# A four-layer graph network: unused 512-column bf16 products between TensorE's stages in the first layer and in the adding walk

### Which function is being tuned?

```python
edge_index = jnp.stack([src, dst])
h = jnp.maximum(_layernorm(x, axis=-1), 0.0)
x = x + _L0_gnn_ref(h, edge_index, ...)          # attention over the edges of each node
h = jnp.maximum(_layernorm(x, axis=-1), 0.0)
x = x + _L1_gnn_ref(h, src, dst, edge_weight, 12500)   # weighted sum of neighbours
h = jnp.maximum(_layernorm(x, axis=-1), 0.0)
x = x + _L2_gnn_ref(h, edge_attr_16, src, dst, ...)    # an MLP on every edge, softmax, sum
h = jnp.maximum(_layernorm(x, axis=-1), 0.0)
x = x + _L3_gnn_ref(h, edge_index, edge_weight, ...)

def _L0_gnn_ref(x, edge_index, W_l, W_r, att, bias):
    ...
    e = jax.nn.leaky_relu(x_l[src] + x_r[dst], NEG_SLOPE) @ att
    e_max = jax.ops.segment_max(e, dst, num_segments=N)
    e_exp = jnp.exp(e - e_max[dst])
    denom = jax.ops.segment_sum(e_exp, dst, num_segments=N)
    alpha = e_exp / denom[dst]
    out = jax.ops.segment_sum(alpha[:, None] * x_l[src], dst, num_segments=N)
    return out + bias

def _L1_gnn_ref(x, row, col, value, size):
    gathered = value[:, None] * x[col]
    return jax.ops.segment_sum(gathered, row, num_segments=size)
```

### Which lines change?

A helper multiplies the bf16 identity by a 512-column bf16 operand into a PSUM bank; nothing reads the result. It runs twice ahead of the waits of `sums` and twice ahead of those of `turn_logits` in the first layer, into bank 7, and once in each segment of the adding walk, into the bank that the segment's sums then start anew. There the wait for the bank comes ahead of the wait for the one-hot rows.

```diff
+def keep_warm(pe, k, bank, count):
+
+    moving = k.iotab[:].unsqueeze(1).broadcast_to([P, G, P])
+    for _ in range(count):
+        pe.matmul(bank.rearrange("p (g n) -> p g n", g=G), k.identb[:], moving, start=True, stop=True, skip_group_check=True)
...
             def sums(g):
 
+                if not mlp:
+                    keep_warm(pe, k, bank[7], 2)
                 pe.wait_ge(s.ones_set, 1)
...
             def turn_logits(g):
+                if not mlp:
+                    keep_warm(pe, k, bank[7], 2)
                 after(pe, s.eh_done, g.c + 1, alone=True)
...
             def sums(g):
+                after(pe, s.r_acc, g.n - R + 1, alone=True)
+                keep_warm(pe, k, k.bank[g.at], 1)
                 after(pe, s.r_hot, g.n + 1, alone=True)
-                after(pe, s.r_acc, g.n - R + 1, alone=True)
                 for i in range(SEG):
```

### Where does the old version spend its time?

The page is one execution under the profiler, slowest core; times in us unless marked ns, Lnnn a source line. Parts: engine busy times, 40 slices in busy tenths (PEclk is TensorE's granted clock), DMA queues, the critical chain, the costliest instruction groups (busy, mean ns, idle before and its releaser), DMA issues. The chain is left out here.

```text
span 17436.2 us, 303784 instructions
## 1 busy us (share of the span) xinstructions
PE 9819.1 (56%) x49436; PEld 8695.5 (50%) x49437; DVE 11167.6 (64%) x44304; ACT 4877.9 (28%) x17581; POOL 8391.6 (48%) x8728
## 2 busy tenths in 40 slices
PE   1000002889888744444796477777777776233334
PEld 1000002888888734444796366666666665233333
DVE  9999993777777743333455377777777776544442
ACT  0022222444444311111000255555555554000001
POOL 0277777555555467777200033333333332577772
PEclk9999999999999999999999988878888787555555
DMA  0000001111111211111221011111111112111112
GB/s 15 13 14 15 15 14 21 25 25 26 25 25 26 27 29 35 35 35 35 57 74 46 23 30 29 29 29 29 29 29 29 29 29 29 29 27 27 27 27 24
DMA packets 1532079, 494.91 MB, mean 28 GB/s; under 512 B 1300174, under 2 KB 1419782, under 8 KB 1531374
## 3 DMA queue, kind: packets, MB, share of 16 engines
q0 software_dynamic: 279040, 306.31, 8.5%
q1 hardware_dynamic: 1252334, 182.62, 7.0%
HBM read 393.01 MB, written 98.20 MB: 28 GB/s over the span
## 5 line engine op out<-in xcount | busy, mean ns | idle before, releaser
L580 POOL DMA_INDIRECT rows<-a_dram,win x1760 | 1660.7, 944 | 4622.9 <-DMA win<-recd_dram 4192.0
L580 POOL DMA_INDIRECT rows<-xl_dram,win x1760 | 1673.4, 951 | 1418.2 <-DMA win<-recd_dram 976.1
L529 POOL DMA_INDIRECT recd_dram<-rec,pos_st x1680 | 1678.4, 999 | 1207.4 <-ACT pos_st L452 693.9
L842 POOL DMA_INDIRECT recs_dram<-rows,place x1760 | 1711.0, 972 | 714.4 <-issue 524.6
L993 POOL DMA_INDIRECT rows<-h_dram,win x1760 | 1667.3, 947 | 780.6 <-issue 535.2
L646 PE MATMUL bank<-identb,shared 128*128 128x128 bf16 x3520 | 447.6, 268 | 2783.9 <-DVE shared L748 2758.4
L646 PEld LDWEIGHTS bank<-identb,shared 128*128 128x128 bf16 x3520 | 311.6, 119 | 2820.1 <-issue 2797.1
L1006 PE MATMUL bank<-rows,ph 128*128 128x64 f32 x3520 | 853.2, 424 | 1530.3 <-DMA rows<-h_dram,win 1530.3
L617 ACT ACTIVATE ph<-eh,nme 128x128 f32<-128x128 f32 x3520 | 1124.6, 390 | 1881.4 <-DVE nme L786 1881.1
L1006 PEld LDWEIGHTS bank<-rows,ph 128*128 128x128 f32 x3520 | 783.5, 328 | 1600.1 <-issue 1600.1
L675 PEld LDWEIGHTS bank<-tab,shared 128*128 128x128 f32 x7040 | 1316.4, 271 | 242.4 <-issue 242.4
(11 more groups left out here) (243 smaller groups left out, 22350.2 us busy)
## 6 DMA issues: line engine op xcount, KB each, us to landing
win<-recd_dram SPq DMA_DIRECT2D x5280, 10.5 KB
shared<-recs_dram SPq DMA_DIRECT2D x520, 134.0 KB, 2.1
rows<-xl_dram,win POOLq DMA_INDIRECT x1760
recs_dram<-rows,place POOLq DMA_INDIRECT x1760
rows<-a_dram,win POOLq DMA_INDIRECT x1760
win<-recs_dram SPq DMA_DIRECT2D x1760, 1.5 KB
rows<-h_dram,win POOLq DMA_INDIRECT x1760
recd_dram<-rec,pos_st POOLq DMA_INDIRECT x1680
```

What stands on the lines that cost most here:

```text
L529: pool.indirect_dma_start(k.recd_dram, bass.IndirectOffsetOnAxis(ap=k.pos_st[:, half, c:c + 1].bitcast(U32), axis=0), k.rec[:, half, c, :] ...
L580: pool.indirect_dma_start(k.rows[:, g.at, i, columns], None, table, bass.IndirectOffsetOnAxis(ap=k.win[:, g.at, i, 0:1].bitcast(U32), axis ...
L842: pool.indirect_dma_start(k.recs_dram, bass.IndirectOffsetOnAxis(ap=k.place[:, g.at, i:i + 1].bitcast(U32), axis=0), k.rows[:, g.at, i, 0: ...
```

### How fast was the old version?

| what | value |
|---|---|
| time before, median of 3 | 17427.43 us (17420.28 to 17433.98) |
| profiled execution: time, span | 17437.96 us, 17436.2 us |
| TensorE busy, matmuls | 9819.1 us (56%) |
| TensorE busy, weight loads | 8695.5 us (50%) |
| VectorE busy | 11167.6 us (64%) |
| ScalarE busy | 4877.9 us (28%) |
| GpSimd busy | 8391.6 us (48%) |

### Did it help?

Change in run time: +1.1%.

The changed kernel took 17618.73 us (median of four, 17610.1 to 17640.98) against 17430.71 us of the kernel before on the same chip: a ratio of 1.011, with a 95% interval of 1.0093 to 1.0128. It is slower by 1.1%.

The account below looks back on a forecast made before the run. TensorE, nearly always busy at 1.2 GHz, was taken to bound both stretches. Between all-low 18,100 us and all-high 16,800 us, a mixture (first layer -130 us, walk -150 us) gave 17,150 us, range 16,800 to 18,080 us.

Parts of the forecast that it names:

- the walk mostly warm (-150 us): Adding walk: the extra columns raise TensorE's clock for most of the walk, saving 150 us.
- the case that the clock stays low: Both stretches: each added product is paid; 440 groups cost about +500 us, 520 walk segments about +180 us: 18,100 us.
- the first layer's gain: First layer: high clock in some two thirds of its time, saving 130 us.
- set a group at some 5.3 us instead of 6.35: First layer, if the clock rises: VectorE's 4.7 us a group sets the pace at some 5.3 us, -450 us.
- the low clock in both stretches: First layer and adding walk: TensorE runs at 1.2 GHz before the change, though the clock column shows 1.00.
- the mixture in the first layer: First layer: clock goes up and down as in layer three, warm in some two thirds of its time, -130 us.
- The mechanism of giving back: Extra columns raise the clock: first-layer sums fall from 1.92 to 1.00 us, other products alike; the walk saves 0.35 us a segment.

### Why was the prediction wrong?

It was forecast that the wide products would raise the clock in part of the first layer and most of the adding walk, and that the kernel would take 17,150 us. It took 17,619 us.

The main cause of the loss is the adding walk: its one product a segment does not raise TensorE's clock, and its time comes on top on the engine that sets the walk's time. The walk went from 961 to 1101 us, 140 of the 181 us between the two profiled executions, at a granted clock of 0.50 throughout; inside the walk a segment took 2.03 us instead of 1.70. Some 13 of the 140 us belong to the changed order of the two waits, which alone took the walk to 974 us; with the walk put back, and the first layer's products left in, the kernel took 17483.28 us, 0.24% over before instead of 1.1%. That it is the missing clock was shown from two sides: with unused f32 products of one column in their place, about as long each, the walk took 1154 us; with three 512-column products in each segment the clock went to 0.99 and the walk to 878 us, below the time of before.

The step that failed first is the adding walk at the high clock for most of its time, "the walk mostly warm (-150 us)". The clock stayed at 0.50 and the walk lost 140 us: that is 290 of the 469 us between forecast and result. The step was carried over from the third layer, where the clock goes up and down, to a walk with another mix, without a row for that mix. The price named for the case that the clock stays low, about +180 us, was near the measured +140.

The step that failed second is the first layer's gain, forecast at -130 us and measured at +37: that at a higher clock VectorE's 4.7 us a group "set a group at some 5.3 us instead of 6.35". VectorE was already setting the 6.35 us. The 4.7 us came from dividing its busy time by about 69 groups, while an idle time of about 5 us after every eight groups, at the turn of the loop, leaves only about 61 in that stretch (246 reductions of the peaks in 1,744 us), so 5.2 us are busy (and TensorE's 5.7 us, from the same division, are 6.3); and the gaps in which VectorE waits for its own last result, or for its own issue, were taken for time that a faster TensorE would give back. The kernel before shows otherwise in its own trace: over the whole first layer the wait of VectorE for the sums of TensorE is 1.6 us, for its own results over 200. These are two of its groups there, in the same columns as on the page (busy us, mean ns, idle before and what ended it):

```profile
L735 DVE TENSOR_TENSOR ts<-bank,cc 128x260 f32<-128x260 f32 x440 | 188.7, 429 | 24.4 <-issue 20.8 <-PE bank L639 1.6
...
L778 DVE TENSOR_TENSOR_SCAN peak<-fresh,peak,ms 128x4 f32 (+1 forms) x440 | 100.9, 229 | 127.0 <-DVE ms L773 125.5
```

TensorE at 90% busy only just fitted under VectorE's pace; it looked like the limit and was not. So in that layer a higher clock has next to nothing to win, and a product at the low clock can only lose: a group with four of them at the low clock takes TensorE 7.80 us, more than VectorE's 6.4. At the high clock a group is through in about 4.2 us, so TensorE soon catches up with VectorE again, and the loss is small. VectorE's waits for TensorE in the layer grew from the 1.6 us above to 17.8 us in the same group of the changed kernel, and to 8.1 us ahead of the peaks of the edges, the larger part of the 37:

```profile
L746 DVE TENSOR_TENSOR ts<-bank,cc 128x260 f32<-128x260 f32 x440 | 188.7, 429 | 40.4 <-issue 20.3 <-PE bank L648 17.8
```

With two more products a group the mean clock rose from 0.73 to 0.81 and the layer came back to 3253 us, against 3247 before and 3285 in the change, and not below.

What was right: the low clock in both stretches, although the profile's clock column showed 1.00 there, which the changed kernel shows outright as 0.50 in the second layer, and the mixture in the first layer, at the high clock in 46% of its time against the two thirds forecast. The mechanism of giving back was right too: f32 products of about the same time with one column cost the first layer 503 us, the 512-column ones 37.

The Trainium skill, "TensorE: Matmul & The Clock Gate", section "What's actually happening", names two states of the clock, half and full rate, and says that the throttled one is the default and that activity releases it. The two levels agree with the trace (0.50 and 1.00); that an engine busy in 1063.62 of 1101 us stays at the low level is what the runs add. The Trainium skill, "TensorE: Matmul & The Clock Gate", section "Wait — 56ns, not 53.3ns?", gives 426.7 and 215.7 ns from one 512-column product to the next at the two levels. The trace agrees: at the high level three products took 0.81 us and one 0.38 us, so (0.81 - 0.38) / 2 = 0.215 us; at the low one a pair took 1.06 us in the first layer and a single product 0.63 us in the adding walk, so 0.43 us.

What stays open is why one product a segment does not raise the clock and three do: no run here shows where between them it turns, and two were not tried. Nor do the runs tell whether it is the columns of the unused products or their type that raises the clock, for the products of one column were f32 and the wide ones bf16.

### What carries over to other kernels?

Before anything is spent to make an engine faster, look at what the other engine in the loop waits for: if its gaps end on its own results or its own issue, it sets the pace, and an engine beside it that is 90% busy need not be the limit. Filler work for a clock is all cost where it does not raise the clock, so read the granted clock by stage after a first trial: the same filler lost 140 us at one product a segment and won 83 us at three. And a clock column at full speed from the start of a trace, before any change of the clock is recorded, should be checked against the duration of the same instruction in a stage where the clock is known.

### What did the runs show of the hardware?

TensorE was busy in 97% of the 1101 us of the adding walk with one product and stayed at 1.2 GHz; with three products it was busy in 90% of the walk's 878 us, at 2.4 GHz for nearly all of it (clock 0.99).

In the first layer VectorE and TensorE stand idle after every eight groups, at each turn of the loop: VectorE's first instruction after the turn follows an idle time of about 5 us that nothing in the profile ends, also in the kernel before. With six products a group, TensorE's transposes ahead of one such pause took 0.38 us and those behind it, after 6.53 us of idle time, 0.58 us, the low clock's time: the pause is one of the places where the clock of the first layer fell again.
